# Layer 0 of a fused two-layer kernel: adapter products in fp32, no adapter splits, three adapter buffers

### What does this kernel compute?

```python
w = weight[adapter_ids]                        # (8, 512, 512), one adapter per sequence
y = einsum('bsi,boi->bso', x, w)               # the adapter product
gate_logits = einsum('bsd,ed->bse', y, gate_w) # 8 experts, the best 2, softmax
result = einsum('bsd,od->bso', y, base_w) + base_b
low = einsum('bsd,erd->ebsr', y, lora_A)       # rank 16 per expert
x = x + result + 2.0 * einsum('ebsr,eor,bse->bso', low, lora_B, w_full)
```

### What was edited?

The adapter product reads the raw fp32 weights and the raw fp32 xT in four fp32 matmuls instead of twelve fp32r ones. All splits of adapter weights and xT are gone, on ScalarE, VectorE and GpSimd, with their buffers and semaphores. The raw adapter weights and xT have three buffers, so three sequences are loaded at the start, and a buffer comes free when the product that read it is done (`s_y`). For sequence 0 the xT is loaded before anything that needs the adapter's number, and the weights come in two halves with a semaphore each.

```diff
@@ -110,18 +110,14 @@
         assert NKEY // 2 <= NA
         trig = [scratch[:, (5 + c) * NA:(6 + c) * NA].rearrange("p (b n) -> p b n", b=B) for c in range(2)]
 
-        w_raw = [keep["raw"], sb("w_raw1", [128, KT, D])[:, :, :]]
+        w_raw = [keep["raw"], sb("w_raw1", [128, KT, D])[:, :, :], sb("w_raw2", [128, KT, D])[:, :, :]]
 
         def borrowed(at, n):
 
             return [w[:, WCOLS + at:WCOLS + at + KT * n].rearrange("p (k n) -> p k n", k=KT) for w in (wg_hi, wg_lo)]
 
         base_hi, base_lo = borrowed(0, D)
-        w_hi, w_lo = [[sb(name, [128, KT, D], F32R)[:, :, :], second]
-                      for name, second in zip(("w_hi", "w_lo"), borrowed(KT * D, D))]
-        xT_hi, xT_lo = [[sb(name, [128, KT, 128], F32R)[:, :, :], second]
-                        for name, second in zip(("xT_hi", "xT_lo"), borrowed(2 * KT * D, 128))]
-        yT_hi, yT_lo = borrowed(2 * KT * D + KT * 128, 128)
+        yT_hi, yT_lo = borrowed(KT * D, 128)
         base_raw = keep["base_raw"]
         lg_raw = sb("lg_raw", [128, KT, NLG])
         lg_hi = sb("lg_hi", [128, KT, NLG], F32R)
...
@@ -207,12 +202,12 @@
             def rows(a, n):
                 return a.rearrange("(o n) -> o n", o=1).to_broadcast([128, n])
 
-            def load_w(b, slot):
+            def load_w(b):
                 a = sp.value_load(ids[0:1, bass.ds(b, 1)], min_val=0, max_val=7)
-                sp.dma_start(w_raw[slot],
-                             t["loraT"][bass.ds(a, 1)].rearrange("o (k p) n -> p (o k) n", p=128)).then_inc(s_w[slot], 16)
-                sp.dma_start(xT_raw[:, slot, :, :],
-                             t["xT"][bass.ds(b, 1)].rearrange("o (k p) n -> p (o k) n", p=128)).then_inc(s_w[slot], 16)
+                sp.dma_start(w_raw[b % 3],
+                             t["loraT"][bass.ds(a, 1)].rearrange("o (k p) n -> p (o k) n", p=128)).then_inc(s_w[b % 3], 16)
+                sp.dma_start(xT_raw[:, b % 3, :, :],
+                             t["xT"][bass.ds(b, 1)].rearrange("o (k p) n -> p (o k) n", p=128)).then_inc(s_w[b % 3], 16)
 
             def load_x(b, slot):
                 sp.dma_start(x_raw[:, slot, :], t["x"][bass.ds(b, 1)].rearrange("o p n -> (o p) n")).then_inc(s_x[slot], 16)
...
@@ -221,14 +216,17 @@
                 sp.dma_start(wg_raw[:, slot], t["wg"][bass.ds(c, 1)].rearrange("o p n -> (o p) n")).then_inc(s_wraw[slot], 16)
 
             sp.dma_start(ids[:, :], t["lora_id"].rearrange("(o b) -> o b", o=1)).then_inc(s_ids, 16)
+            sp.dma_start(xT_raw[:, 0, :, :], t["xT"][0:1].rearrange("o (k p) n -> p (o k) n", p=128)).then_inc(s_w[0], 16)
             sp.dma_start(seq_i[:, :], rows(t["seq"], B)).then_inc(s_ang, 16)
             sp.dma_start(tok[:, :], t["tok"]).then_inc(s_ang, 16)
             sp.dma_start(invf[:, :], rows(t["invf"], 64)).then_inc(s_ang, 16)
             sp.wait_ge(s_ids, 16)
-            load_w(0, 0)
+            first = sp.value_load(ids[0:1, 0:1], min_val=0, max_val=7)
+            sp.dma_start(w_raw[0][:, 0:HK2], t["loraT"][bass.ds(first, 1), 0:D // 2].rearrange("o (k p) n -> p (o k) n", p=128)).then_inc(s_w0[0], 16)
+            sp.dma_start(w_raw[0][:, HK2:KT], t["loraT"][bass.ds(first, 1), D // 2:D].rearrange("o (k p) n -> p (o k) n", p=128)).then_inc(s_w0[1], 16)
             sp.dma_start(ident[:, :], t["ident"]).then_inc(s_const, 16)
             sp.dma_start(lg_raw[:, :, :], t["lgT"].rearrange("(k p) n -> p k n", p=128)).then_inc(s_low_w, 16)
-            load_w(1, 1)
+            load_w(1)
             sp.dma_start(iota8[:, :], rows(t["keyno"][0:E0], E0)).then_inc(s_const, 16)
             sp.dma_start(base_raw[:, :, :], t["baseT"].rearrange("(k p) n -> p k n", p=128)).then_inc(s_base, 16)
             sp.dma_start(lb_raw[:, :], t["loraBT"]).then_inc(s_base, 16)
...
@@ -239,13 +237,15 @@
             sp.dma_start(normw[:, 0, :], rows(t["qn"], 128)).then_inc(s_const, 16)
             sp.dma_start(normw[:, 1, :], rows(t["kn"], 128)).then_inc(s_const, 16)
             load_wg(0, 0)
+            load_w(2)
             load_x(1, 1)
             load_wg(1, 1)
 
-            def next_w(b, slot):
-
-                wait_alone(sp, s_tick_sp, (s_blo, 2 * b - 2), (s_bpl, b - 1))
-                load_w(b, slot)
+            def next_w(b):
+
+                if b > 2:
+                    wait_alone(sp, s_tick_sp, (s_y, b - 2))
+                load_w(b)
 
             def next_x(b, slot):
                 wait_alone(sp, s_tick_sp, (s_xb, b - 1))
...
@@ -256,10 +256,9 @@
             for q in range(4):
                 sp.dma_start(pages[32 * q:32 * q + 32, :], t["pages"][q:q + 1, :].to_broadcast([32, B * LT])).then_inc(s_pages, 16)
             sp.dma_start(row_in[:, :], t["row_in"]).then_inc(s_pages, 16)
-            next_w(2, 0)
-            next_w(3, 1)
+            next_w(3)
             for n in range(2, B - 2):
-                next_w(n + 2, n % 2)
+                next_w(n + 2)
                 next_x(n, n % 2)
             sp.wait_ge(s_mask, 2)
             sp.dma_start(dram["mask"], mask).then_inc(s_mst, 16)
...
@@ -280,15 +279,7 @@
         def _(pool):
             G = nc.gpsimd
 
-            def split_adapter(n, slot):
-
-                pool.wait_ge(s_bhi, 3 * n + 3)
-                G.tensor_tensor(w_lo[slot][:, HK2:KT, :], w_raw[slot][:, HK2:KT], w_hi[slot][:, HK2:KT, :].bitcast(F32),
-                                ALU.subtract).then_inc(s_bpl, 1)
-
             def step(n, slot):
-                if n < B - 2:
-                    split_adapter(n + 2, slot)
                 wait_alone(pool, s_tick_pool, (s_x[slot], (n // 2) * 16 + 16))
                 if n > 1:
                     pool.wait_ge(s_x1, n - 1)
...
@@ -312,7 +301,7 @@
             for g in range(HK):
                 G.tensor_scalar(keep["rows"][:, B * LT * g:B * LT * (g + 1)], pages_f[:, :], float(64 * PAGE * g), None, ALU.add).then_inc(s_rows, 1)
             pool.wait_ge(s_rows, 2 + HK)
-            pool.wait_ge(s_blo, 2 * B - 2)
+            pool.wait_ge(s_y, B - 1)
             load_kv(nc, pool, t, keep, 0, 0)
             load_kv(nc, pool, t, keep, 1, 1)
 
...
@@ -354,13 +343,6 @@
                 V.tensor_tensor(rope[:, :, n, 0, 64 * half:64 * half + 64], trig[1], own, ALU.mult).then_inc(s_tables, 1)
                 V.scalar_tensor_tensor(out=rope[:, :, n, 1, 64 * half:64 * half + 64], in0=trig[0],
                                        scalar=(1.0 if half else -1.0), in1=other, op0=ALU.mult, op1=ALU.mult).then_inc(s_tables, 1)
-
-            def split_adapter(n, slot):
-                dve.wait_ge(s_bhi, 3 * n + 1)
-                V.tensor_tensor(w_lo[slot][:, 0:HK2, :], w_raw[slot][:, 0:HK2], w_hi[slot][:, 0:HK2, :].bitcast(F32),
-                                ALU.subtract).then_inc(s_blo, 1)
-                dve.wait_ge(s_bhi, 3 * n + 2)
-                V.tensor_tensor(xT_lo[slot], xT_raw[:, slot], xT_hi[slot].bitcast(F32), ALU.subtract).then_inc(s_blo, 1)
 
             def gates(n, before=None):
 
...
@@ -451,13 +429,6 @@
         @block.scalar
         def _(act):
             A = nc.scalar
-
-            def split_adapter(n, slot):
-
-                act.wait_ge(s_w[slot], (n // 2) * 32 + 32)
-                A.activation(w_hi[slot][:, 0:HK2, :], w_raw[slot][:, 0:HK2], ACT.Copy).then_inc(s_bhi, 1)
-                A.activation(xT_hi[slot], xT_raw[:, slot], ACT.Copy).then_inc(s_bhi, 1)
-                A.activation(w_hi[slot][:, HK2:KT, :], w_raw[slot][:, HK2:KT], ACT.Copy).then_inc(s_bhi, 1)
 
             def chunk_hi(n, slot):
 
...
@@ -543,12 +510,16 @@
                     mm = PE.matmul(out, a, w, start=start and m == 0, stop=stop and m == len(terms) - 1)
                 return mm
 
-            def adapter(n, slot):
-
-                pe.wait_ge(s_blo, 2 * n + 2)
-                pe.wait_ge(s_bpl, n + 1)
-                product(p_y[:, :], [((xT_hi[slot][:, k], xT_lo[slot][:, k]), (w_hi[slot][:, k], w_lo[slot][:, k]))
-                                    for k in range(KT)]).then_inc(s_y, 1)
+            def adapter(n):
+
+                if n > 0:
+                    pe.wait_ge(s_w[n % 3], (n // 3) * 32 + 32 - (16 if n % 3 == 0 else 0))
+                for k in range(KT):
+                    if n == 0 and k % HK2 == 0:
+                        pe.wait_ge(s_w[0], 16)
+                        pe.wait_ge(s_w0[k // HK2], 16)
+                    mm = PE.matmul(p_y[:, :], xT_raw[:, n % 3, k], w_raw[n % 3][:, k], start=(k == 0), stop=(k == KT - 1))
+                mm.then_inc(s_y, 1)
 
             def low_turn(n):
                 pe.wait_ge(s_low, n + 1)
```

More of the change, by code:

```diff
@@ L132, in layer0 @@
         bias = sb("bias", [128, D])
-        xT_raw = sb("xT_raw", [128, 2, KT, 128])
+        xT_raw = sb("xT_raw", [128, 3, KT, 128])
         x_raw = sb("x_raw", [128, 2, D])
@@ L171, in layer0 @@
         s_bias = sem("l0_bias")
-        s_w = [sem("l0_w0"), sem("l0_w1")]
+        s_w = [sem("l0_w0"), sem("l0_w1"), sem("l0_w2")]
+        s_w0 = [sem("l0_w0_front"), sem("l0_w0_back")]
```

(8 more changed lines are left out.)

### Where does the old version spend its time?

One profiled execution on the slowest core, in us unless ns is written; L12 is line 12 of the kernel. 1 busy time (PEld: TensorE's weight loads), 2 busy tenths in 40 slices (PEclk: granted clock), 3 DMA queues, 4 the chain that ended last, 5 costly groups with the idle time before them and its releaser, 6 DMA issues. The chain is left out here.

```text
span 1312.3 us, 28002 instructions
## 1 busy us (share of the span) xinstructions
PE 1250.8 (95%) x7416; PEld 1097.9 (84%) x7416; DVE 924.2 (70%) x2281; ACT 687.0 (52%) x1912; POOL 845.9 (64%) x946
## 2 busy tenths in 40 slices
PE   4993999999999999999999999999999999999797
PEld 3773888888888888888888888888888888888686
DVE  6962777777777777777777777777777777777365
ACT  5531555555555555555555555555555555555221
POOL 2646677777777777777677777777777777775100
PEclk9986999999999999999999999999999999999899
DMA  7843433444333433343334433433333333431201
GB/s 261 300 154 126 103 93 102 110 101 110 107 110 106 104 103 100 97 108 110 101 106 110 106 106 105 105 91 105 110 100 110 107 110 105 103 106 37 68 29 40
DMA packets 76261, 143.25 MB, mean 109 GB/s; under 512 B 19394, under 2 KB 32586, under 8 KB 76242
## 3 DMA queue, kind: packets, MB, share of 16 engines
q1 hardware_dynamic: 61650, 103.15, 28.3%
q0 software_dynamic: 12288, 33.57, 8.8%
q10 hardware_dynamic: 2304, 6.29, 1.3%
HBM read 134.44 MB, written 8.53 MB: 109 GB/s over the span
## 5 line engine op out<-in xcount | busy, mean ns | idle before, releaser
L886 ACT ACTIVATE P<-P,nb,rstd 128x640 f32<-128x640 f32 x256 | 235.2, 920 | 322.9 <-DVE nb L976 316.5
L61 POOL DMA_INDIRECT raw<-in_kv,row_at x256 | 249.6, 975 | 114.9 <-issue 62.1
L970 DVE CUSTOM_DVE_ANT_0 P<-bank,mask 128x640 f32<-128x640 f32 x256 | 211.0, 824 | 128.5 <-PE bank L791 119.0
L877 ACT ACTIVATE pT_hi<-bank 128x512 fp32r<-128x512 f32 x320 | 179.1, 611 | 158.8 <-PE bank L808 158.8
L952 DVE TENSOR_TENSOR pT_lo<-bank,pT_hi 128x512 fp32r<-128x512 f32 x320 | 201.6, 675 | 1.3 <-ACT pT_hi L877 1.2
L808 PEld LDWEIGHTS bank<-ident,P 128*128 128x128 f32 x1280 | 146.3, 140 | 38.7 <-ACT P L886 21.7
L808 PE MATMUL bank<-ident,P 128*128 128x128 f32 x1280 | 174.2, 275 | 3.3 <-ACT P L886 3.3
L763 PE MATMUL b_q<-wg_hi,xT 128*128 (+1 forms) x512 | 138.2, 391 | 0.0
L815 PE MATMUL b_o<-pT_hi,v_hi 128*128 128x512 f32 x320 | 136.5, 427 | 1.6 <-DVE pT_lo L952 1.6
L815 PE MATMUL b_o<-pT_lo,v_hi 128*128 128x512 f32 x320 | 126.4, 395 | 0.0
L815 PE MATMUL b_o<-pT_hi,v_lo 128*128 128x512 f32 x320 | 125.7, 393 | 0.0
(11 more groups left out here) (210 smaller groups left out, 2752.5 us busy)
## 6 DMA issues: line engine op xcount, KB each, us to landing
xT<-x1T_dram SPq DMA_DIRECT2D x64, 512.0 KB, 3.9
wg_raw<-in_wg SPq DMA_DIRECT2D x71, 320.0 KB, 2.9
bc<-rden_dram SPq DMA_DIRECT2D x64, 256.0 KB, 3.8
mask<-mask_dram SPq DMA_DIRECT2D x64, 160.0 KB, 3.1
raw<-in_loraT SPq DMA_DIRECT2D x4, 1024.0 KB, 6.0
w_raw<-in_loraT SPq DMA_DIRECT2D x4, 1024.0 KB, 6.4
x1T_dram<-base_raw ACTq DMA_DIRECT2D x8, 512.0 KB, 3.0
raw<-in_kv,row_at POOLq DMA_INDIRECT x256
```

Of the source, the lines that this page charges most:

```text
L61: pool.indirect_dma_start(keep["kv"][:, slot, a].rearrange("p a d -> p (a d)"), None, rows, bass.IndirectOffsetOnAxis(ap=keep["row_at"][sl ...
L877: A.activation(pT_hi[:, k % NPT], bank[(k % 4) // 2][:, 512 * (k % 2):512 * (k % 2) + 512], ACT.Copy).then_inc(s_pth, 1)
L886: A.activation(P[:, h], P[:, h], ACT.Exp, bias=nb[:, h:h + 1], scale=rstd[:, par, h:h + 1], accum_out=den[:, h:h + 1]).then_inc(s_ex, 1)
L970: V.tensor_tensor_reduce(out=halves(P[:, h]), in0=bank[h % 2][:, :].rearrange("p (t n) -> p t n", t=2)[:, :, 0:NKEY // 2], in1=halves(mask ...
```

### How long did it take before?

| | before |
|---|---|
| median time | 1319.65 us |
| the profiled execution's own time | 1314.07 us |
| its span in the trace | 1312.3 us |
| TensorE busy over the span | 1250.8 us (95%) |
| VectorE, ScalarE, GpSimd busy over the span | 924.2, 687.0, 845.9 us |
| the last matmul group of layer 0 starts | 101.02 us |
| the first matmul group of the attention starts | 114.22 us |
| TensorE, 80 to 100 us: busy, granted clock | 17.24 of 20 us, 0.91 |
| DMA share, 41 to 50 us | 0.94 (307 GB/s) |
| mean of one adapter split: ScalarE half w, xT, half w | 1.06, 0.62, 1.05 us |
| VectorE half w, xT; GpSimd half w | 1.22, 1.22 us; 2.58 or 2.73 us (by buffer) |

### Did it help?

Run time stayed within half a per cent, down by 0.47%.

The kernel after takes 1313.12 us (5 runs, 1312.16 to 1313.90), the kernel before beside it 1319.94 us (5 runs, 1319.64 to 1321.18): 6.8 us less. The ratio from all runs is 0.9953 (95% interval 0.9934 to 0.9971); the plain quotient of these two medians is 0.9948. The profiled execution after is one of the timed ones, 1312.16 us. The profiled execution of before took 1314.07 us, so the two traces differ by 1.9 us only; where the other 5 us are is the first question of the experiments.

What follows compares the result with a forecast made beforehand. TensorE was taken to bound layer 0, whose gain goes one to one into the end. Terms: 4.9 + 4 - 5.7 = 3.2 us faster, rounded up to 4, giving 1315.7 us, range 1309 to 1322.

Steps and rivals of the forecast that it cites:

- The stalls: In layer 0's turns: the stall on lowT's low part, slower passes and small stalls mostly go, about 4 us won.
- The product: TensorE's adapter product: four fp32 matmuls take 3.8 us instead of 2.85, adding 0.95 us in each of seven turns.
- Four combinations of high and low parts: In the adapter product: each operand counts as a high and a low part, so a product takes 16/12 of 2.85 us.
- The start: Start of layer 0: the first product no longer waits for splits, first transpose of y at about 17 us, 4.9 us won.
- One product hidden behind the wait for the base weights: One of seven turns' added 0.95 us hides behind that wait, leaving a cost of 5.7 us.
- a freer first turn: First turn: ScalarE and VectorE are freer there, so the sum of 3.2 us is rounded up to 4.
- What layer 0 wins goes one to one into the end: Attention starts behind the last turn and page gathers, its own work untouched, so layer 0's gain or loss reaches the end.
- The opposite case: Adapter product: fp32 weight loads don't overlap, about 5.4 us each, seven turns add 18 us, time 1329 us; slower 0.19.

### Why was the prediction right, and where its terms were not?

**The main cause.** The kernel got faster because the removed splits ended a collision between VectorE and GpSimd that made TensorE stall and lose its clock. Before the change, GpSimd's 2.6 us split of half an adapter and VectorE's split of xT ran side by side. VectorE's takes 0.68 us if it starts first and 2.83 us if GpSimd's is already running; in the latter case TensorE waited 2.3 to 2.5 us for the low part of lowT, and then worked at half clock (granted clock 0.50 for 3.6 us in one such turn): four 512-column passes spanned 1.91 us instead of 1.09. Such a turn takes 12.6 to 14.6 us instead of 8.54. One removal shows it: with GpSimd's split taken out of the kernel before, and VectorE's and ScalarE's splits and all twelve passes left in, it took 1310.0 us (ratio 0.9934, 0.9908 to 0.9959), while the whole change gives 1313.1 us (0.9953). The order of the two starts decided every case: in three traces that have both splits, 16 xT splits that began 0.26 to 0.45 us ahead of GpSimd's took 0.68 or 0.69 us, and 8 that began 0.22 to 0.84 us behind it took 2.83 to 2.87 us. What the removal of ScalarE's and VectorE's splits adds was not measured by itself. With all splits out and twelve passes in six of the eight products the kernel took 1307.5 us, 2.5 us less than with GpSimd's alone out, but the intervals of these two overlap.

The Trainium skill bears on this in "SBUF — State Buffer", in its part on the two sides of SBUF: VectorE and GpSimd share a port pair; of a GpSimd instruction and a VectorE instruction with two inputs in SBUF, such as these splits, the one that starts first holds it for its whole length, while the other one blocks. The traces agree in both orders: 0.68 us when VectorE was 0.37 us ahead, 2.83 us when GpSimd was 0.84 us ahead.

**The direction and the time.** The forecast was 1315.7 us, within 1309 to 1322, and faster; measured was 1313.1 us. The mechanism it named (fewer stalls and an earlier start against a dearer product) is the one that acts, but each term was off. That the time came within 2.6 us is partly luck: the start was put 3.4 us too high, and the stalls, put too low, and the product, put 1.7 us too dear, made up for it.

- *The stalls, forecast at 4 us.* This term was sized too small, and it is the step that failed most. It was read from one trace, whose execution took 1314.07 us while the timed ones took 1319.6 to 1321.2; both numbers stood in the table, and the gap was not asked about. In that trace the six turns lost 5.6 us. In a second trace of the same kernel, of an execution of 1320.68 us, three turns stalled instead of one, the six turns lost 14.2 us (65.47 against 51.24), and the attention started at 120.91 us instead of 114.22. After the change none of the six stalls, and they take 55.36 us.
- *The product, forecast at 3.8 us instead of 2.85, 5.7 us in all.* It takes 3.44 us. Four combinations of high and low parts, each as dear as an fp32r pass, are more than it costs: a record, of which a product has eight, takes 0.43 us, while two of the old passes take 0.475. With twelve fp32r passes over constant operands in the place of each of six fp32 products the six turns took 51.31 us and the kernel 1307.5 us: the product costs 4.05 us in these turns (0.59 us a product and 0.08 us between the transposes and it).
- *The start, forecast at 4.9 us.* Only 1.5 us of it came. The first product did end at 14.2 us, but TensorE then waited for constants (rotary weights) that it doesn't itself read, until 20.41 us, and ran the next product mostly at half clock (5.5 instead of 3.4 us, granted clock 0.55). With that wait moved, the first transpose came at 14.25 us but turn 0 grew from 10.85 to 14.52 us, since the base and low-rank weights landed at 17.9 us. In that trace the attention starts 2.5 us earlier, and the median is 1311.6 us; the intervals don't tell it from the kernel after.
- *One product hidden behind the wait for the base weights.* Turn 0 has no idle time after the change, where before it waited 1.38 us for the low part of the low-rank weights; yet it took 10.85 us against 10.49 and 8.91 us in the two traces of before, as its product ran at the lower clock. The 0.8 us that the forecast added for a freer first turn didn't come either.
- *What layer 0 wins goes one to one into the end.* This held: from the start of the last turn the attention follows after 25.0 to 25.4 us in all three traces, and the rest takes 1198.0 to 1198.4 us. TensorE's own last matmuls don't set this time: it is idle for 12.5 to 14.5 us of it, while GpSimd works out page numbers and issues eight gathers.

Set beside the slower of the two traces of before, the sum is: first transpose 1.15 us earlier (21.56 to 20.41), turn 0 1.94 us longer, six turns 10.11 us shorter, from there to the attention 0.42 us longer: 8.9 us, and the executions differ by 8.5 (1320.68 to 1312.16). Beside the milder one it is 2.2 and 1.9 us. The median difference, 6.8 us, lies between the two.

The opposite case that was named, an fp32 matmul that doesn't overlap its weight loads and a product of 5.4 us, didn't come; no row gave that price. Products of such a length occur only where TensorE had been idle before. The second product after the change took 5.5 us, mostly at the lower of the clock's two levels, 1.2 of 2.4 GHz (granted clock 0.55). The very first took 5.70 us, and its weight loads came 0.85 us apart until 12.0 us, twice the 0.43 us of later ones, though the granted clock reads 1.00 there; why is open. The Trainium skill says in "FP8 and Floating Point Precision", under the notes on TensorE's precision, that a true fp32 product takes four passes. Four passes of 512 columns at 2.4 GHz, at one cycle a column, would be an estimated 0.85 us, and the trace's 3.44 us for four matmuls, 0.86 us each, agrees.

**What the rest of the change does.** The third buffer wins nothing: with two the kernel took 1311.5 us (ratio 0.9946). The fp32 product with all splits left in took 1318.0 us (0.9995, 0.9982 to 1.0008), no different from before: its price was made up by fewer stalls. In its trace one xT split of the six turns was late, where the slower trace of before has three; that the longer product let VectorE catch up is read from that trace alone. It is the condition for removing the splits, and costs 4 us of what the removal wins.

### What carries over to other kernels?

Compare the profiled execution's own time with the median before reading a stall's size from a trace: here a gap of 0.4% meant that the trace showed fewer stalls than most executions have. Where VectorE and GpSimd both run elementwise work on SBUF close to TensorE's path, work on GpSimd is not free here: a late low part cost the wait of 2.3 us and nearly as much again at half clock. Paying TensorE 20% more for a product can be right when it takes the helper engines off the path, but an early start is worth only what the next wait in line lets through.

### What did the runs show of the hardware?

- The same program had one, or three, turns stalled in two executions, decided by whether VectorE's instruction started 0.3 to 0.4 us ahead of GpSimd's or 0.2 to 0.8 us behind it. The runs of before beside the experiments spread from 1314.5 to 1322.2 us. That the change narrows this spread isn't shown: its 5 runs span 1312.2 to 1313.9 us, but the 5 runs of before beside them span no more, 1319.6 to 1321.2 us.
- Four fp32 matmuls of 512 columns took 3.44 us, less than 16/12 of the 2.85 us that twelve fp32r passes took. They show eight records and so eight weight loads, where the fp32r passes had twelve: 0.215 us for a quarter of an fp32 matmul against 0.2375 us for an fp32r pass.
- TensorE fell towards half clock after waits of 0.68 and 0.61 us in one turn, with no longer wait in it (granted clock 0.67 from 73.90 to 78.50 us, in the kernel before without GpSimd's split). A single wait of 0.96 us in another run (the fp32 product with all splits left in) left the granted clock at 1.00 for the 13.9 us behind it, and one of 0.60 us in the kernel before did so for the rest of its turn.
